# Four columns of the tridiagonal step moved from SBUF tiles to PSUM words

## The edit

The tiles `av`, `um`, `dm` and `sgh`, one SBUF column for each step, go. In their place stand four fixed words of each PSUM partition: columns 1 to 3 of bank 7 and column 500 of bank 2. All four are written and read by DVE alone, once per step and in the same order as before. The diff:

```diff
@@ -142,18 +142,14 @@
 
 
         F = sb("F", P, 3 * (STEPS + 2) + 1)
-        av = sb("av", P, STEPS)
         RXS = sb("RXS", P, 2, N)
         RPS = sb("RPS", P, 2, N)
         yv = sb("yv", P, STEPS)
         sq = sb("sq", P, STEPS)
-        sgh = sb("sgh", P, STEPS)
         SG = sb("SG", P, STEPS)
         SB = sb("SB", P, STEPS)
         v1 = sb("v1", P, STEPS)
         rv = sb("rv", P, STEPS)
-        um = sb("um", P, STEPS)
-        dm = sb("dm", P, STEPS)
         nw = sb("nw", P, STEPS)
         xms = sb("xms", P, STEPS)
         colp = sb("colp", P, STEPS)
@@ -473,6 +469,8 @@
             def x_(k, n):
                 return F[0:n, 3 * k + 3:3 * k + 4]
 
+
+            av, um, dm, sgh = bank[7][:, 1:2], bank[7][:, 2:3], bank[7][:, 3:4], bank[2][:, 500:501]
 
             lo, w, wk, t0, t1 = (bi[:, i:i + 1] for i in range(5))
             lam, half = bi[:, 5:6], bi[:, 6:7]
@@ -854,23 +852,23 @@
                 leaf_part(k, 0)
 
                 dve.wait_ge(s_sq, k + 1)
-                ch.mark(TS(sgh[0:m, c], DX[0:m, 2:3], 0.0, 0.5, ALU.is_lt, ALU.subtract))
+                ch.mark(TS(sgh[0:m], DX[0:m, 2:3], 0.0, 0.5, ALU.is_lt, ALU.subtract))
                 if k > 0:
 
                     dve.wait_ge(s_qg, k)
 
                 dve.wait_ge(s_ax, k + 1)
                 if k > 0:
-                    ch.mark(STT(out=av[0:m, c], in0=x_(k - 1, m), scalar=DX[0:m, 1:2], in1=AX_[0:m, 0:1],
+                    ch.mark(STT(out=av[0:m], in0=x_(k - 1, m), scalar=DX[0:m, 1:2], in1=AX_[0:m, 0:1],
                                 op0=ALU.mult, op1=ALU.subtract, reverse1=True))
                     ch.wait(back=1)
                 else:
                     ch.wait()
-                ch.mark(STT(out=SG[0:m, c], in0=sq[0:m, c], scalar=1e-9, in1=sgh[0:m, c], op0=ALU.max, op1=ALU.mult))
+                ch.mark(STT(out=SG[0:m, c], in0=sq[0:m, c], scalar=1e-9, in1=sgh[0:m], op0=ALU.max, op1=ALU.mult))
                 leaf_part(k, 1)
                 if k > 0:
                     ch.wait(back=1)
-                    STT(out=yv[0:m, c], in0=qg[0:m, k - 1:k], scalar=DX[0:m, 0:1], in1=av[0:m, c],
+                    STT(out=yv[0:m, c], in0=qg[0:m, k - 1:k], scalar=DX[0:m, 0:1], in1=av[0:m],
                         op0=ALU.mult, op1=ALU.subtract, reverse1=True).then_inc(s_y, 1)
                 else:
                     dve.tensor_copy(yv[0:m, c], AX_[0:m, 0:1]).then_inc(s_y, 1)
@@ -884,26 +882,26 @@
 
                 dve.wait_ge(s_sb, k + 1)
                 dve.wait_ge(s_y, k + 1)
-                ch.mark(TT(um[0:m, c], yv[0:m, c], SB[0:m, c], ALU.mult))
+                ch.mark(TT(um[0:m], yv[0:m, c], SB[0:m, c], ALU.mult))
                 dve.wait_ge(s_rv, k + 1)
                 leaf_part(k, 4)
 
                 if k > 0:
                     dve.wait_ge(s_col, k)
                 ch.wait()
-                ch.mark(TT(dm[0:n, c], cols[0:n, c] if k > 0 else A1[0:n, n:n + 1], um[0:n, c], ALU.subtract))
+                ch.mark(TT(dm[0:n], cols[0:n, c] if k > 0 else A1[0:n, n:n + 1], um[0:n], ALU.subtract))
                 leaf_part(k, 5)
 
                 dve.wait_ge(s_dy, k + 1)
                 ch.mark(STT(out=nw[0:m, c], in0=SB[0:m, c], scalar=xy[0:m, c], in1=y1[0:m, c],
                             op0=ALU.mult, op1=ALU.subtract))
                 ch.wait(back=1)
-                TT(F[0:n, 3 * k + 4:3 * k + 5], dm[0:n, c], rv[0:n, c], ALU.mult).then_inc(s_pg, 1)
+                TT(F[0:n, 3 * k + 4:3 * k + 5], dm[0:n], rv[0:n, c], ALU.mult).then_inc(s_pg, 1)
                 leaf_part(k, 6)
                 ch.wait()
 
                 dve.wait_ge(s_xms, k + 1)
-                STT(out=x_(k + 1, n), in0=xms[0:n, c], scalar=nw[0:n, c], in1=um[0:n, c],
+                STT(out=x_(k + 1, n), in0=xms[0:n, c], scalar=nw[0:n, c], in1=um[0:n],
                     op0=ALU.mult, op1=ALU.add).then_inc(s_x, 1)
                 leaf_part(k, 7)
 
```

## The computation

```python
degv = A.sum(axis=0) + A.sum(axis=1) - jnp.diagonal(A)
dinv = degv ** (-0.5)
Ln = dinv[:, None] * (jnp.diag(degv) - A) * dinv[None, :]
_, U = jnp.linalg.eigh(Ln)
agg = jnp.einsum('vn,bvd->bnd', U, h)          # h = relu(layernorm(x))
out = relu(agg @ W1 + b1) @ W2 + b2
...                                            # theta, phi, g, softmax, batch norm -> z
return x + jnp.einsum('nv,bvd->bnd', U, z) + z
```

## The kernel as it stood

| what | value |
|---|---|
| time, median of 3 runs | 766.16 us (765.86 to 766.37) |
| span of the profiled execution, slowest core | 764.3 us |
| spans of the 8 cores | 761.7 to 764.3 us |
| busy over the span: DVE, PE, POOL, ACT | 693.3, 393.8, 280.2, 246.2 us |
| 20 to 60 us (steps without leaf work): DVE, POOL, PE busy of 40 us | 31.95, 22.68, 34.68 us |
| 110 to 270 us (steps with leaf work): DVE, POOL, PE busy of 160 us | 158.32, 94.41, 102.31 us |
| mean of `q2` (L915, an add of two SBUF columns), 120 to 480 us | 142 ns |

### Its profile

One profiled execution on the slowest core, in us unless ns is written; L12 is line 12 of the kernel. 1 busy time (PEld: TensorE's weight loads), 2 busy tenths in 40 slices (PEclk: granted clock), 3 DMA queues, 4 the chain that ended last, 5 costly groups with the idle time before them and its releaser, 6 DMA issues.

```text
span 764.3 us, 14224 instructions; the slowest of 8 cores (761.7 to 764.3 us)
## 1 busy us (share of the span) xinstructions
PE 393.8 (52%) x2444; PEld 314.7 (41%) x2444; DVE 693.3 (91%) x4984; ACT 246.2 (32%) x965; POOL 280.2 (37%) x1166
## 2 busy tenths in 40 slices
PE   4882047776655544333225316620000179999996
PEld 3772046665544433222113215410000058877873
DVE  6788999999999999999998999999999848888883
ACT  1220023333333343334332219920000034454552
POOL 2551035655555555555552003320000014434432
PEclk9999999999999999999999999975555569999999
DMA  4000000000000000000000003300000001122111
GB/s 87 1 2 0 0 2 1 2 2 1 3 2 0 3 1 3 2 1 3 2 1 2 13 0 91 105 1 0 0 0 0 0 1 52 53 56 75 52 53 52
DMA packets 9406, 13.88 MB, mean 18 GB/s; under 512 B 2666, under 2 KB 3298, under 8 KB 9315
## 3 DMA queue, kind: packets, MB, share of 16 engines
q1 hardware_dynamic: 9315, 12.97, 6.3%
HBM read 9.03 MB, written 3.93 MB: 17 GB/s over the span
## 4 chain that ended last, share of the span: by engine, by line
DVE 51%; issue 22%; PE 20%; ACT 3%; DMA 2%; POOL 1%; DVEq 0%; POOLq 0%; ACTq 0%; SPq 0%
PE bank L1913 9%; DVE yv L873 3%; DVE F L906 2%; DVE dm L894 2%; DMA xin<-in_x_dram 2%; DVE av L864 2%; DVE F L901 2%; DVE sgh L857 2%; PE bank L1978 2%; DVE q L911 2%; DVE nw L898 2%; DVE lf L695 2%; DVE k L920 1%; DVE rv L882 1%; DVE qg L925 1%
## 5 line engine op out<-in xcount | busy, mean ns | idle before, releaser
L1405 ACT ACTIVATE sq<-bank 119x1 f32<-119x1 f32 (+58 forms) x118 | 19.5, 166 | 269.2 <-PE bank L1780 269.2
L1788 PE MATMUL bank<-F,yv 119*119 119x2 f32 (+58 forms) x236 | 42.8, 250 | 107.0 <-DVE yv L873 106.9
L1788 PEld LDWEIGHTS bank<-F,yv 119*119 119x119 f32 (+58 forms) x236 | 32.5, 192 | 128.2 <-DVE yv L873 128.1
L1760 PE MATMUL bank<-C,F 118*118 118x118 f32 (+58 forms) x236 | 53.5, 322 | 44.7 <-DVE F L901 44.5
L1699 POOL TENSOR_TENSOR outL<-outA,outH 121x512 fp32r<-121x512 f32 x16 | 20.7, 1291 | 135.4 <-DVE outH L424 135.4
L1599 POOL TENSOR_TENSOR colp<-LQ,RPS 118x1 f32<-118x1 f32 (+58 forms) x117 | 21.8, 187 | 110.5 <-ACT RPS L1367 110.5
L1760 PEld LDWEIGHTS bank<-C,F 118*118 118x118 f32 (+58 forms) x236 | 32.2, 191 | 54.8 <-DVE F L901 54.7
L1685 POOL TENSOR_TENSOR prn<-pr,rsum 128x512 f32<-128x512 f32 x32 | 33.2, 1057 | 55.9 <-DVE rsum L1315 55.9
L1768 PE MATMUL bank<-C,F 118*118 118x118 f32 (+58 forms) x236 | 51.4, 313 | 0.0
L1878 PE MATMUL bank<-C,ev 120*120 120x120 f32 x1 | 0.5, 456 | 86.2 <-DVE bi L971 86.2
L1784 PE MATMUL bank<-F,LQ 119*119 119x1 f32 (+58 forms) x236 | 40.5, 240 | 0.0
(11 more groups left out here) (552 smaller groups left out, 1824.2 us busy)
## 6 DMA issues: line engine op xcount, KB each, us to landing
xin<-in_x_dram SPq DMA_DIRECT2D x16, 240.0 KB, 2.9
xres<-in_x_dram SPq DMA_DIRECT2D x16, 240.0 KB, 3.0
out_dram<-res SPq DMA_DIRECT2D x16, 240.0 KB, 2.7
w_sb<-in_L_gnn_W_dram SPq DMA_DIRECT2D x2, 256.0 KB
C<-consts_dram SPq DMA_DIRECT2D x1, 326.0 KB, 4.3
gwb<-in_L_gnn_g_w_dram SPq DMA_DIRECT2D x1, 60.0 KB
thb<-in_L_gnn_th_w_dram SPq DMA_DIRECT2D x1, 60.0 KB
phb<-in_L_gnn_ph_w_dram SPq DMA_DIRECT2D x1, 60.0 KB
```

Source lines behind the costliest of these rows:

```text
L1760: mm(bank[0][0:n, 0:n], spread(F[0:n, 3 * k + 4:3 * k + 5], n), ident[0:n, 0:n], start=True, stop=True).then_inc(s_row, 1)
L1788: mm(bank[4][0:m, k:k + 129:128], spread(yv[0:m, k:k + 1], m), F[0:m, 3 * k + 2:3 * k + 4], start=True, stop=True).then_inc(s_dy, 1)
```

## Expected

The prediction took DVE to set the pace in the 118 steps; 10.2 us from 96 steps with leaf work plus 4.8 us from 22 without gave 15 us less, so 751 us, 741 to 761 in 8 of 10 cases.

## Timing with the edit

Faster: a run takes 1.6% less time than it did.

The kernel with the four columns in PSUM takes 754.07 us (median of 4 runs, 753.82 to 754.15) against 766.19 us for the kernel before (765.86 to 766.37): the ratio is 0.9842, 95% interval 0.9829 to 0.9856, 12.1 us less. The span of the profiled execution falls from 764.3 to 752.3 us.

A forecast was written before the change was run, and what follows sets the result against it.

The forecast's parts named there:

- The cause: yv and the product into F, each reading two SBUF columns, wait for POOL's long subtraction over a shared way into SBUF.
- two pairs of ends in one step of the trace: Step without leaf work: yv ends at 41.51, POOL's RPS subtraction at 41.50; F at 42.59, POOL's RXS subtraction at 42.57.
- PSUM operands cost nothing to read: On DVE, reading PSUM costs nothing visible: v1 reads it in 141 ns, q2 from SBUF alone takes 142.
- The way to a slower kernel: DVE's PSUM writes visible 0.05 us later: four dependent hand-overs in 118 steps cost 24 us, giving 775 us; slower 0.10.
- The sum: Gain over the loop's 118 steps: 10.2 us with leaf work and 4.8 us without, 15 us together.
- the term of the 96 steps: Steps with leaf work: F from 220 to about 141 ns, yv from 228 to about 200; 0.106 us each, 10.2 us.
- The term of the 22 steps without leaf work: yv and F lose about 0.15 us each; 0.22 of these 0.30 us counted, xms and gr being close behind: 4.8 us.
- The leaf work gave nothing back: Some gain, no size given, goes back where earlier leaf work with two SBUF operands meets the same POOL instruction.

## Review

### Why the prediction was right, and where its sum was off

**The cause was as forecast.** The main cause of the 12.1 us is that two DVE instructions of each step, the one that makes yv and the product into F, no longer wait for POOL's subtraction on the matrix. Each read two SBUF columns; such an instruction, when it met a running subtraction, ended 5 to 19 ns behind POOL's end (27 of 27 yv and 92 of 93 products into F) instead of after its own 0.14 to 0.22 us. The prediction read this off two pairs of ends in one step of the trace, which turned out to stand for the loop. Three runs bear it out. With POOL's subtractions cut to one column and DVE's code untouched, F fell from 220 to 151 ns. With the same cut in the changed kernel the time was 751.09 us, against 751.61 us in the kernel before with that cut, so the PSUM columns had nothing left to win. And with every column left in SBUF but one operand of yv and F given as something other than a second SBUF tensor, the kernel took 756.93 us, 10.0 us less than the 766.97 us beside it.

The Trainium skill, page "SBUF — State Buffer", section "Who interferes with whom", says that a DVE instruction with two SBUF inputs contends with a GpSimd instruction that reads SBUF, because its second input comes through an interface that the two share, and that one with at most one SBUF input does not, outside the modes that use both ports. The traces agree: of the products into F that met a running subtraction, 92 of 93 were held until its end before, and none of 90 was held after. That it is POOL's reading, and not its writing, which holds DVE is not separated by any run here.

**PSUM operands cost nothing to read.** The prediction took this from a subtraction that already read PSUM in 141 ns. It held: in steps 38 and 62, where F met no subtraction before the change, it took 150 and 141 ns with both columns in SBUF and 148 and 140 with one in PSUM.

The Trainium skill, page "VectorE: DVE Perf Modes", section on the TRN2 errata, lists a fixed 58 cycles from SBUF and 120 from PSUM for VectorE, at 0.96 GHz some 65 ns more for a PSUM source (an estimate from that table, beside which the section itself has a measured fixed term of about 150 cycles in place of the 58). These rows do not show it, and the measurement decides.

**The way to a slower kernel did not open.** It was that a write to PSUM reaches the next instruction 0.05 us later, worth 24 us. The four instructions that now write PSUM had rows 2 to 8 ns longer. From the start of av to the start of yv, which reads it, the steps shown have 0.25 us with av in SBUF (40.89 to 41.14) and 0.26 with av in PSUM (41.35 to 41.61). With POOL cut short the kernel with these writes was no slower than the one without.

**The sum was too large, 15 against 12.1 us.** The step that was mis-sized is the term of the 96 steps in which DVE also runs the leaf work, the 15-entry side computation: 0.106 us each (79 ns for F and 28 for yv, which is 0.107), 10.2 us in all. Between steps 16 and 110 the loop fell from 283.60 to 275.66 us, 0.084 us a step, 7.9 us. F and yv themselves shortened about as much as forecast: their rows in these steps sum to 8.0 and 2.2 us less. The term left three things out. The four instructions that write PSUM became longer, by 2.4 us together. Two more instructions with two SBUF columns shortened, SG by 1.2 us and the store of x by 0.6; the others became 0.6 us longer. And a row's length is not time on the path: neighbouring rows of DVE overlap, so that all rows of the step together shrank by 9.0 us, but DVE's busy time by 7.9 (280.2 to 272.3 us), as much as the loop. A mean over a hundred steps also hid that the gain was uneven: it was 0.168 us a step in steps 16 to 48 and 0.020 in steps 80 to 110, because POOL's subtraction becomes shorter.

**The term of the 22 steps without leaf work came out near by luck: two errors offset each other.** It was 0.22 us for each, 4.8 us, with 0.08 of the two stretches given up because POOL's products xms and gr come close behind. The first 14 intervals gave 0.279 us each, 3.91 us, and the rows of yv and F in them sum to 3.8 us less: both stretches came back whole. PE's product on F started 0.05 us after F's end in both kernels, so a shorter F reached PE in full. DVE did come to wait for gr: 0.17 us ahead of `k` in the steps 3 to 15 (0.24 in step 12), where before it waited so in step 12 alone. But in steps 3 to 11 what follows from `k` is not on the chain that ended last, which runs from yv over PE's products and the square root on ACT to the next yv. The last 7 intervals gave 0.04 us in all, since the subtraction had become short there. The prediction carried a row of step 9 over to step 115.

The next limit in those early steps is PE, not POOL: before the change PE stood idle for 0.13 to 0.21 us ahead of its product on F in nearly all of the steps 1 to 15, and after it for 0.04 us at most. By these rows a still earlier F would win next to nothing there.

**The leaf work gave nothing back.** The prediction allowed for leaf instructions with two SBUF operands running into the same POOL subtraction once they came earlier. The rows of the leaf work between steps 16 and 110 sum to 211.1 us before and after: one instruction of it became 16 ns longer (153 to 169) and another 16 ns shorter (256 to 240). With POOL's subtractions cut to one column they sum to 207.8 us, so some 3 us of such waits were there before and are there still.

### What to carry to other kernels

When a small DVE instruction with two SBUF tensor operands takes longer than its kind, lay its end beside the ends on POOL. If they fall together over many steps, DVE was most likely waiting for POOL's instruction; here no idle time stood in front of it, only its row was longer, and cutting POOL's work short settled it. Give it one SBUF tensor operand: put a DVE-only temporary into PSUM, or turn one operand into a pointer scalar. Moving two columns gave 10.5 us here, moving four 12.1, and the pointer scalars 10.0. Size the gain from the stretch of each part of the loop, not from one step or from the mean, where the other engine's instruction shrinks along the way.

### What the runs showed of the hardware that was not expected

An SBUF pointer scalar beside an SBUF tensor did not wait for POOL: yv and F in that form took 205 and 198 ns with the subtraction running, though they read as many SBUF columns as before. F in this form is 55 ns longer than with a PSUM operand (143 ns), yet the kernel won only some 2 us less than with the four columns in PSUM, not the 6.5 us that 55 ns in 118 steps would make. The rows of its four writers are 26 ns a step shorter than those that write PSUM; where the rest went is not shown.

A DVE write of one column to PSUM showed rows about 8 ns longer than the same write to SBUF (sgh 147 against 139, um 155 against 147). With POOL cut short the kernel with such writes still took no longer (751.09 against 751.61 us). POOL's subtraction had the same mean before and after, 305 and 304 ns for the first of the two: it was DVE that waited.
